# Gathers issued further ahead, a fused weighted sum in the dense mixture, and one pair's keys and values made during routing

**Trace summary.** The page is one execution under the profiler, slowest core; times in us unless marked ns, Lnnn a source line. Parts: engine busy times, 40 slices in busy tenths (PEclk is TensorE's granted clock), DMA queues, the critical chain, the costliest instruction groups (busy, mean ns, idle before and its releaser), DMA issues.

```text
span 720.0 us, 12068 instructions
## 1 busy us (share of the span) xinstructions
PE 537.7 (75%) x4193; PEld 369.0 (51%) x4193; DVE 347.1 (48%) x974; ACT 270.7 (38%) x572; POOL 185.7 (26%) x220
## 2 busy tenths in 40 slices
PE   3898999888998799799835773899955212389880
PEld 2565666655755456566434663566522211267650
DVE  4555676656553555466551013555534566332222
ACT  2254655544446466456502221355524100122211
POOL 3104153344120244300003651000000100435631
PEclk9998999999999999799955995799967555599996
DMA  7252312122122000133114754222100100033413
GB/s 224 59 129 48 72 42 67 42 53 55 45 61 74 1 0 21 43 74 78 24 32 138 242 158 131 68 63 60 41 1 0 58 1 0 27 104 110 122 38 97
DMA packets 69612, 48.70 MB, mean 68 GB/s; under 512 B 8370, under 2 KB 63412, under 8 KB 69556
## 3 DMA queue, kind: packets, MB, share of 16 engines
q1 hardware_dynamic: 65300, 42.18, 21.8%
q0 software_dynamic: 2496, 4.59, 2.7%
q10 hardware_dynamic: 1760, 1.19, 0.6%
HBM read 23.63 MB, written 5.44 MB: 40 GB/s over the span
## 4 chain that ended last, share of the span: by engine, by line
PE 57%; DVE 13%; DMA 8%; issue 7%; POOL 7%; ACT 5%; SPq 1%; DVEq 0%; ACTq 0%; POOLq 0%
PE bank L817 6%; PE bank L834 6%; PE bank L836 5%; DMA x_slot<-table,gather_of 5%; PE bank L846 5%; PE bank L802 4%; PE bank L1147 4%; PE bank L770 3%; PE bank L771 3%; PE bank L858 3%; PE bank L986 2%; POOL token_sums L667 2%; PE bank L1157 2%; ACT q_st L1280 2%; PE bank L996 1%
## 5 line engine op out<-in xcount | busy, mean ns | idle before, releaser
L1294 ACT ACTIVATE probs<-bank 128x512 f32<-128x512 f32 x160 | 95.6, 598 | 109.8 <-PE bank L836 108.7
L1569 DVE TENSOR_REDUCE neg_max<-bank 128x4 f32<-128x512 f32 x160 | 107.6, 687 | 28.1 <-PE bank L817 26.5
L817 PE MATMUL bank<-k_blk,q_st 128*128 128x512 f32 x160 | 87.8, 554 | 8.0 <-DVE neg_max L1569 2.6
L834 PE MATMUL bank<-q_blk,k_st 128*128 128x512 f32 x160 | 82.6, 516 | 0.7 <-DVE max_t L1575 0.6
L836 PE MATMUL bank<-max_t,selm 128*128 128x128 bf16 x640 | 66.1, 228 | 0.0
L846 PE MATMUL bank<-probs,v_pad 128*32 128x128 f32 x1280 | 59.4, 282 | 4.3 <-ACT probs L1294 4.2
L836 PEld LDWEIGHTS bank<-max_t,selm 128*128 128x128 bf16 x640 | 37.8, 101 | 39.6 <-issue 38.8
L770 PE MATMUL bank<-qk_hi,sel 128*128 128x256 f32 x144 | 45.9, 339 | 11.8 <-DVE qk_lo L1555 5.8
L1147 PE MATMUL bank<-kv,w_all 128*128 128x320 f32 x128 | 43.7, 493 | 0.8 <-ACT kv L1449 0.6
L555 POOL COPY v_pad<-v_st 128x128 f32<-128x128 f32 x32 | 11.5, 361 | 126.0 <-PE bank L846 118.3
L846 PEld LDWEIGHTS bank<-probs,v_pad 128*32 128x32 f32 x1280 | 27.6, 108 | 28.9 <-ACT probs L1294 14.6
(11 more groups left out here) (319 smaller groups left out, 1031.9 us busy)
## 6 DMA issues: line engine op xcount, KB each, us to landing
q_blk<-q_st SPq DMA_DIRECT2D x160, 64.0 KB, 2.0
k_blk<-k_st SPq DMA_DIRECT2D x128, 64.0 KB, 2.0
w_all<-in_w SPq DMA_DIRECT2D x8, 512.0 KB, 4.6
hid<-in_w SPq DMA_DIRECT2D x7, 512.0 KB, 5.3
w_all<-in_g SPq DMA_DIRECT2D x8, 256.0 KB, 2.8
w_all<-in_u SPq DMA_DIRECT2D x8, 256.0 KB, 3.1
w_all<-in_d SPq DMA_DIRECT2D x8, 256.0 KB, 2.9
table<-x_row SPq DMA_DIRECT2D x6, 256.0 KB, 2.6
```

The source lines that it names most:

```text
L817: pe.matmul(dst[:, :], q_st[:, q.e, g, :], k_blk[:, q.e, g, :], start=not mask, stop=True, skip_group_check=True).then_inc(s_ready, 1)
L834: pe.matmul(dst[:, :], k_st[:, q.u.k % 2, q.e, g, :], q_blk[:, q.e, g, :], start=not mask, stop=False, skip_group_check=True)
L1294: act.activation(probs[:, g, :], SHIFT[g % 2][:, :], ACT.Exp, scale=q.u.layer.scale).then_inc(exp_done, 1)
L1569: dve.tensor_reduce(neg_max[:, q.e, QUAD * g:QUAD * (g + 1)], SCORE[g % 2][:, :].rearrange("p (h k) -> p h k", h=QUAD), AX_X, ALU.max, neg ...
```

**Starting point.**

| | us |
|---|---|
| time, median of 3 runs (716.08 to 716.76) | 716.13 |
| the profiled execution's own time | 721.79 |
| its span | 720.0 |
| TensorE busy | 537.7 (75%) |
| VectorE busy | 347.1 (48%) |
| ScalarE busy | 270.7 (38%) |
| GpSimd busy | 185.7 (26%) |
| dense mixture, from its first part to the next attention's start | 231 to 293 |
| tile mixture of layer 1 | 386 to 432 |
| handover to the last attention | 432 to 452 |
| slot mixture of the last FFN | 624 to 702 |

**Reference program.**

```python
# layer 0, FFN: one shared and seven routed experts, all computed for every token, weighted by a top-2 router
g = einsum('th,ehi->tei', xt, Wg_r); u = einsum('th,ehi->tei', xt, Wu_r)
combined = einsum('tei,eih,te->th', silu(g) * u, Wd_r, wts)
out = shared + combined
# layer 1, FFN: eight experts, each token keeps only the best one
h = gelu(einsum('td,edh->teh', flat, W1)); y = einsum('teh,ehd->ted', h, W2)
out = w_top1[:, None] * take(y, top1)
# layer 2, attention: keys and values come from the context alone, queries from normed x
q = query @ Wq + bq; k = key @ Wk + bk; v = value @ Wv + bv
p = softmax(where(mask == 0, -1e9, q k / sqrt(DK)))
x = (p v) @ Wo + bo
# layer 3, FFN: eight experts with a capacity of 320 token rows each, top-2
```

**Change tried.** The dense mixture's weighted sum moves: ScalarE's scaling and GpSimd's addition go, and VectorE makes one fused multiply-add per block of 128 tokens, from PSUM into x_mid. In the tile mixture six row buffers replace four, and the third and fourth tiles' weights wait until the first two gathers have landed. In the slot mixture the gathers of an expert are issued one expert earlier in GpSimd's order. The keys and values of the last attention's first pair (`EARLY`) are made around the routing of layer 1's FFN, and only its queries remain to be projected where THIRD starts.

```diff
+EARLY = THIRD[0]
+ROW_TILES = 6
-        tile_x = [x_slot[:, n % 2, n // 2, :] for n in range(4)]
+        tile_x = [x_slot[:, n % 2, n // 2, :] for n in range(ROW_TILES)]
...
+            fill_keys(EARLY, 0)
+            fill_keys(EARLY, 1)
             sp.wait_ge(experts_ready, 1)
             for j in range(TILES1):
                 wait(sp, tile_y, j - 3)
+                if j in (2, 3):
+                    sp.wait_ge(tile_loaded[j - 2], 16)
...
-                wait(pool, tile_ps, j - 3)
-                pool.indirect_dma_start(tile_x[j % 4], ...).then_inc(tile_loaded[j % 4], 16)
+                n = j % ROW_TILES
+                wait(pool, tile_ps, j - ROW_TILES + 1)
+                pool.indirect_dma_start(tile_x[n], ...).then_inc(tile_loaded[n], 16)
...
-            for j in range(4):
+            for j in range(ROW_TILES):
                 gather(j)
             pool.wait_ge(send_ready, 1)
             for j in range(TILES1):
-                if j + 4 < TILES1:
-                    gather(j + 4)
+                if j + ROW_TILES < TILES1:
+                    gather(j + ROW_TILES)
                 send(j)
...
-            slots(0)
-            slots(1)
+            for e in range(3):
+                slots(e)
             pool.wait_ge(send_ready, 2)
             for e in range(E3):
-                if e + 2 < E3:
-                    slots(e + 2)
+                if e + 3 < E3:
+                    slots(e + 3)
                 results(e)
...
             attention(SECOND, -1)
+            project_early_keys()
             decay()
+            stack_early_keys()
             transpose_inputs(F1)
             route(F1)
             tile_counts()
             token_map(NB, TILES1)
+            pe.wait_ge(gather_ready, 1)
+            project_values(EARLY)
+            pe.wait_ge(v_ready, EARLY.k + 1)
             tile_mixture()
...
-                    if q > 0:
-                        scale_half(q - 1)
...
-                pool.tensor_tensor(cut, cut, scaled[:, q % 2, :].rearrange("p (c d) -> p c d", d=D), ALU.add).then_inc(acc_done, 1)
...
+                def add_half(q):
+                    th, e, p = q // E0, q % E0, q % 2
+                    dve.wait_ge(y_ready, q + 1)
+                    wait(dve, acc_done, q)
+                    for c in range(4):
+                        b = 4 * th + c
+                        m = dve.scalar_tensor_tensor(x_mid[:, b, :], (PV, POST)[p][:, c * P:(c + 1) * P], wts[:, b, e:e + 1], x_mid[:, b, :], ALU.mult, ALU.add)
+                    m.then_inc(acc_done, 1)
...
                     dve.tensor_tensor(hid[:, q % 2, 0, :], bank[2 + q % 2][:, :], silu[:, q % 2, :], ALU.mult).then_inc(hid_ready, 1)
+                    if q > 0:
+                        add_half(q - 1)
```

More of the change, by code:

```diff
@@ L279, in flamingo @@
         w0 = w_all[:, :, :].rearrange("p e n -> p (e n)").rearrange("p (e c n) -> p e c n", c=3, n=P)
-        scaled = decayed[:, :, :].rearrange("p (q c) d -> p q (c d)", q=2)
         hid = sb("hid", [P, NH, 4, HALF])
@@ L339, in flamingo @@
         rot_ps, rope_done, rope_sum = sem("rot_ps"), sem("rope_done"), sem("rope_sum")
+        early_ps = sem("early_ps")
         qk_ps, v_ps, v_ready, vpad_ready = sem("qk_ps"), sem("v_ps"), sem("v_ready"), sem("vpad_ready")
@@ L354, in flamingo @@
             sem("gu_ready"), sem("silu_ready"), sem("hid_ready"), sem("y_ready"), sem("acc_done"))
-        ffn_done, w0_loaded, y_scaled, wts_ready = sem("ffn_done"), sem("w0_loaded"), sem("y_scaled"), sem("wts_ready")
+        ffn_done, w0_loaded = sem("ffn_done"), sem("w0_loaded")
         low_hi, low_q_ps, low_q_ready = sem("low_hi"), sem("low_q_ps"), sem("low_q_ready")
@@ L369, in flamingo @@
         counts_ps, experts_ready = sem("counts_ps"), sem("experts_ready")
-        tile_loaded, w_loaded, sums1_sent = ([sem(f"{name}{n}") for n in range(4)] for name in ("tile_loaded", "w_loaded", "sums1_sent"))
+        w_loaded, sums1_sent = ([sem(f"{name}{n}") for n in range(4)] for name in ("w_loaded", "sums1_sent"))
+        tile_loaded = [sem(f"tile_loaded{n}") for n in range(ROW_TILES)]
         tile_ps, tile_t, up_ps, gelu_ready, tile_y = sem("tile_ps"), sem("tile_t"), sem("up_ps"), sem("gelu_ready"), sem("tile_y")
@@ L421, in attention @@
                             sp.dma_start(w0[:, :, c, :], a[name].rearrange("e k n -> k e n")).then_inc(w0_loaded, 16)
-                    if u.fresh:
+                    if u.fresh and u is not EARLY:
                         fill_keys(u, 0)
@@ L607, in _ @@
             attention(FIRST)
[L610 to L621, removed]
-                pool.tensor_tensor(cut, cut, scaled[:, q % 2, :].rearrange("p (c d) -> p c d", d=D), ALU.add).then_inc(acc_done, 1)
+            plain_roots(1)
+            input_roots(SECOND[0])
+            input_roots(SECOND[1])
             attention(SECOND, -1)
@@ L627, in gather @@
             def gather(j):
-                wait(pool, tile_ps, j - 3)
-                pool.indirect_dma_start(tile_x[j % 4], None, table1, bass.IndirectOffsetOnAxis(ap=gather_of[:, j:j + 1], axis=0)).then_inc(tile_loaded[j % 4], 16)
+                n = j % ROW_TILES
+                wait(pool, tile_ps, j - ROW_TILES + 1)
+                pool.indirect_dma_start(tile_x[n], None, table1, bass.IndirectOffsetOnAxis(ap=gather_of[:, j:j + 1], axis=0)).then_inc(tile_loaded[n], 16)
             def send(j):
@@ L746, in project @@
                     pe.matmul(STACK[:, 2 * P:4 * P], w_mla[:, 3, :], xin, start=True, stop=True).then_inc(rot_ps, 1)
+                elif u is EARLY:
+                    pe.wait_ge(kst_ready[0], u.k + 1)
+                    pe.matmul(PROJ[:, 0:2 * P], W["wq_2"], xin, start=True, stop=True).then_inc(qk_ps, 1)
                 else:
@@ L750, in project, with project_early_keys, stack_early_keys @@
                     pe.matmul(PROJ[:, 2 * P:4 * P], W[f"wk_{n}"], cin, start=True, stop=True).then_inc(qk_ps, 1)
+            def project_early_keys():
+                pe.wait_ge(qst_ready, 2 * EARLY.n)
+                pe.matmul(PROJ[:, 2 * P:4 * P], W["wk_2"], pair(ctx_t[:, EARLY.b:EARLY.b + 2, :]), start=True, stop=True).then_inc(early_ps, 1)
+            def stack_early_keys():
+                pe.wait_ge(khi_ready, EARLY.k + 1)
+                pe.wait_ge(klo_ready, EARLY.k + 1)
+                for part in range(2):
+                    stack(1, part).then_inc(keys_ps, 1)
             def project_values(u):
@@ L917, in attention @@
                         transpose_products(old)
-                    if back and back.fresh:
+                    if back and back.fresh and back is not EARLY:
                         project_values(back)
@@ L945, in attention @@
                         values(me, 3)
-                    if front and front.fresh and front.layer is not MLA:
+                    if front and front.fresh and front.layer is not MLA and front is not EARLY:
                         stack_keys(front, 0)
@@ L961, in transpose_inputs @@
                     pe.wait_ge(xn_ready, blk.a0 + th + 1)
+                    if blk is F1 and th == 1:
+                        pe.wait_ge(kst_ready[1], EARLY.k + 1)
                     for c in range(4):
                         src = x_row if blk in (F1, F3) else xn
-                        m = pe.transpose(bank[6 + th][:, c * P:(c + 1) * P], src[:, 4 * th + c, :], ident)
+                        m = pe.transpose(bank[7 - th][:, c * P:(c + 1) * P], src[:, 4 * th + c, :], ident)
                     m.then_inc(xnt_ps, 1)
@@ L993, in down @@
                     pe.wait_ge(hid_ready, q + 1)
-                    wait(pe, y_scaled, q - 1)
+                    wait(pe, acc_done, q - 1)
                     for c in range(4):
@@ L1022, in dense_mixture @@
                 pe.wait_ge(hid_ready, PARTS0)
-                pe.wait_ge(y_scaled, PARTS0)
+                pe.wait_ge(acc_done, PARTS0)
             def low_rank():
@@ L1074, in rows_of @@
                 def rows_of(j):
-                    n = j % 4
-                    pe.wait_ge(tile_loaded[n], 16 * (j // 4 + 1))
+                    n = j % ROW_TILES
+                    pe.wait_ge(tile_loaded[n], 16 * (j // ROW_TILES + 1))
                     wait(pe, tile_t, j)
@@ L1267, in high_parts @@
                     act.activation(qk_hi[:, 0, :, :], src[:, 0, :, :], ACT.Copy).then_inc(qhi_ready, 1)
+                elif u is EARLY:
+                    act.activation(qk_hi[:, 0, :, :], src[:, 0, :, :], ACT.Identity, bias=C["bq2"]).then_inc(qhi_ready, 1)
                 else:
@@ L1272, in high_parts, with high_early_keys @@
                     act.activation(qk_hi[:, 1, :, :], src[:, 1, :, :], ACT.Identity, bias=C[f"bk{n}"]).then_inc(khi_ready, 1)
+            def high_early_keys():
+                wait(act, keys_ps, 2 * EARLY.k)
+                act.wait_ge(early_ps, 1)
+                src = PROJ[:, 2 * P:4 * P].rearrange("p (e k) -> p e k", e=2)
```

(22 more changed lines are left out.)

**Estimate beforehand.** TensorE was taken to set the pace, apart from holes waiting for gathers or one key-making chain. Terms: -7 - 5 - 5 + 0.5 + 3 - 1.5 = -15 us, so 701 us, 8 times in 10 between 694 and 709.

**Effect.** Faster: a run takes 4.1% less time than it did.

The changed kernel takes 686.8 us (median of 4 runs, 686.65 to 687.26) where the kernel before takes 716.44 us (median of 4, 716.08 to 717.15). The ratio is 0.9586, 95% interval 0.957 to 0.9603: 28 to 31 us less. The profiled execution took 686.89 us, its span is 685.1 us. The profiled execution of before (721.79 us) lay some 5 us above its median, so the spans differ by 34.9 us.

The account below looks back on a forecast made before the run.

Parts of the forecast that it names:

- the terms for the gathers and the handover: Waits for gathers: 7 us off the tile mixture, 5 us off the slot mixture; handover to the last attention: 5 us off.
- the step with the wrong sign: Dense mixture: VectorE's fused adds, about 1.2 us per part, make it the limit in 257 to 269 us; some 3 us lost.
- the shorter tail behind the last part: End of the dense mixture: the shorter tail after the last part gives 1.5 us back.
- The slot mixture, mis-sized: Slot mixture: gathers ahead of the sends on GpSimd, which has room; 5 us off, of 7.3 us of waits.
- The handover, nearly right: Last attention's start: without key stacking, its copies and the value projection, queries are stacked about 5 us earlier.
- The 0.5 us charged to the routing: First routing: the key work reappears there, where TensorE waits for the norms; 0.5 us added.
- The tile mixture, mis-sized the other way: Tile mixture: 7 us off, of 13.1 us of waits for gathers, because weights then land little ahead of use.

**Why the prediction was wrong.**

The prediction was 701 us (694 to 709); the kernel took 686.8. The direction held, by the terms for the gathers and the handover; half of the gain was missed, most of it in the dense mixture, which was forecast as a loss.

**The main cause of the gain** is that TensorE's holes are gone, and with them slow stretches of its clock behind them. By stage, from the profiles of before and after: 10.0 us in the last FFN's slot mixture, where gathers no longer stand behind sends (with that alone the stage took 75.8 us, before 86.0); 9.4 us in the dense mixture and the attention behind it, where GpSimd's additions no longer hold VectorE up and ScalarE's scaling is off the path (147.3 us before, 137.9 with the fused sum alone); 8.1 us at the handover and in the last attention, whose first keys are ready; 4.7 us in the tile mixture. That is 32.2 us in two profiles. Timed each by itself the slot gathers gave 7.5 us, the fused sum 8.4, the early keys 5.3 and the tile gathers 3.7, 24.9 in sum and each known to some 3 to 4 us either way; the whole change was timed at 29.6 us.

**The dense mixture, the step with the wrong sign.** The prediction added the fused sum's 1.2 us a part to VectorE's busy time, made VectorE the limit for four parts and charged 3 us, less 1.5 for the shorter tail behind the last part. The price of the adds was right (1.12 us a part), and so was the tail (4.45 us before, 3.02 after). What failed was to take VectorE's busy time of before as work. Part of it was VectorE standing still behind GpSimd: four normalising operations took 2.88 us beside two additions and 0.87 without, small operations of 0.17 to 0.19 us took 0.93 to 1.20. In the 12.00 us concerned VectorE was busy 8.60 us before, some 2.6 of them in three such operations, and after the change only 9.26 of 10.80, with the adds in it; the prediction had 13.4.

In place of the loss of 1.5 us the stage and the attention behind it gained 9.4: 2.1 at the hole where TensorE waited for the held-up operations, 1.7 in slow products behind it, 1.2 mostly because ScalarE's scaling (1.14 us) no longer stands ahead of two table loads and the next silu, 1.4 in the tail, and 3.4 in the attention behind, which began at a granted clock of 0.52 before and 1.00 after, less 0.4 elsewhere. That GpSimd's additions have such a price was shown by putting 16 of them, which nothing reads, back beside the fused sum: the kernel took 696.99 us, a ratio of 0.9739 against 0.9586, about 11 us (4 to 18 by the interval), and normalising operations of 2.89 us, a hole of 3.23 us and the slow products came back. There VectorE carried the sum as well, so this is the price of the additions beside the fused sum; how the 9.4 us divide is read from the rows of the two profiles.

The Trainium skill, "SBUF — State Buffer", section "Who interferes with whom", says that VectorE shares one pair of SBUF ports with GpSimd, that this pair is "an exclusive lock", that an operation of VectorE with two SBUF inputs contends with a GpSimd operation that reads SBUF, and that `tensor_scalar` can need the pair too. The traces agree: the held-up small operations end within 0.06 us of the addition beside them, and operations with one of their inputs in PSUM pass: four fused adds that started at 266.59 beside an addition that nothing reads (266.16 to 267.43) took 1.11 us, and the product of silu and up part (`hid`) at 274.94 in the kernel before, beside an addition from 273.86 to 275.13, 0.69 us, the same as alone. By that rule, moving the sum to VectorE's PSUM input takes the conflict away, and after the change the normalising operations take 0.87 us.

**The clock, a term that was missing.** The prediction counted holes and no slow stretch behind them. In the stages that the change shortened, the granted clock of the kernel before fell to about 0.5, 1.2 GHz, behind the hole of 3.2 us in the dense mixture (1.7 us lost: from the first of the slow products to the next part's 5.10 us, 3.42 in after), behind the end of the dense mixture (64.3 us for the attention there, 60.9 after the change), and behind two of three gathers in the slot mixture (2.9 us). These are 8 of the 32 us. That the slot mixture's products were slow by the clock and not by traffic was seen when its holes were filled with other products: the 16 records of an expert's up products took 4.82, 4.82 and 4.88 us behind them, not 6.26, 4.82 and 6.34. At the other two places the granted clock of the rows stands alone. The Trainium skill, "TensorE: Matmul & The Clock Gate", Part 1, puts it as "the default state is throttled, and activity releases the throttle"; the rows agree, with a granted clock of 1.00 throughout once the holes were filled.

**The slot mixture, mis-sized.** The prediction took 5 of 7.3 us of TensorE's waits for gathers off the stage. All 7.3 went, GpSimd had room (busy 38.15 of 67.80 us), and 2.9 us of clock came on top.

**The handover, nearly right.** The queries of the last attention were to be stacked 5 us earlier: from the load of the tile sums to the first scores it was 17.6 us before and 11.9 after, 5.7 less. The granted clock was 0.50 where the key work stood in before (441.78 to 448.53), so this is its price at the lower level. Up to the end of the last attention 8.1 us went in the profiles. The other 2.4 us go with a slow stretch at 459 to 462 us in before; such stretches came and went in other kernels with early and late keys, so they aren't proven to be this part's. The 0.5 us charged to the routing, where the keys are now made, didn't show: it took 23.2 us before and 23.1 after.

**The tile mixture, mis-sized the other way.** 7 us were foreseen. With the gathers early, TensorE's waits for gathers fell from 13.1 to 2.6 us, its waits for weights rose from 1.0 to 5.2, and the stage became 4.7 us shorter. Of these, 1.9 us are the first gather, which landed in 2.81 us instead of 4.69 with the third and fourth tiles' weights held back. The tile gathers alone, with that hold, made 3.7 (1.2 to 6.2) us when timed.

**What to carry to other kernels.**

Before work is moved onto an engine by adding up its busy time, look at what its operations cost when the other engines are quiet: here time that VectorE spent held up by GpSimd was shown as busy, and it was a reason to move GpSimd's work over rather than to leave it there. Price a hole in TensorE with what comes behind it: in this kernel three of four holes of 2.3 to 3.2 us in the two mixtures cost another 1.4 to 1.7 us each at about half clock. Where a queue issues loads and stores in program order, put the load ahead of the store that waits for a result; what it then runs into is the next load, here the weights.

**What the runs showed of the hardware that was not expected.**

A GpSimd addition of 128x512 holds an operation of VectorE on 128x28 elements for its whole 1.27 us, while operations of VectorE with an input in PSUM pass (0.69 us for a product of 128x512 beside an addition, as alone).

A hole of 2.55 us and one of 2.42 us were followed by a lower granted clock (0.73 and 0.53 in the windows behind them), one of 2.33 us wasn't.

The same first stream of work took 202.6 to 210.5 us in eight profiles. In the quickest of them the mean granted clock from 40 to 200 us was 1.00, in before 0.96; whether the clock alone makes the difference wasn't tried.
